# Input quantisation split around the first up-projection pass, with more slots for up weights

## The diff under test

Tiles 0 to 3 are quantised ahead of the up-projection, tiles 4 to 7 at steps 1, 8, 15 and 22 of its first pass. The transforms of x tiles 5 and 6 follow the last output weight row. The sums get a third slot for their later chunks and run through chunks 3 to 31 first, then 0 to 2; chunks 0 and 1 stay in their slots and are not loaded a second time. The second loading of `w_up` has six slots, four of which can be filled before the sums end.

```diff
+F_AFTER = (1, 3, 5, 8, 11)
+F_LOAD = (2, 4, 6, 9, 12, 14, 15)
+EARLY = 4
+LATE = {4: 1, 5: 8, 6: 15, 7: 22}
...
-    for j in range(7):
-        seq += [("o", 2 * j), ("o", 2 * j + 1), ("f", j)]
-    return seq + [("o", 14), ("o", 15)]
+    for h in range(NH):
+        seq.append(("o", h))
+        if h in F_AFTER:
+            seq.append(("f", F_AFTER.index(h)))
+    return seq + [("f", 5), ("f", 6)]
...
-        fx = [at(8192 * t, D) for t in range(7)] + [at(114688, D)]
+        fx = [at(o, D) for o in (0, 8192, 65536, 184448, 32768, 40960, 49152,
+                                 114688)]
         fm = at(57344, D)
-        fc_ = at(65536, D)
+        fc_ = at(16384, D)
         xq = at(73728, NCH * T, BF16)
         bob = at(90112, D)
         q16 = [at(122880 + 4096 * i, D, F16) for i in range(2)]
-        fa = [at(172032 + 2048 * i, 512) for i in range(2)]
+        fa = [at(24576 + 2048 * i, 512) for i in range(2)]
+        absd = at(102400, D, BF16)
...
-        wst = [at(o, D) for o in (155648, 163840, 147456)]
+        wst = [at(o, D) for o in (155648, 163840, 147456, 106496, 65536,
+                                  184448, 176256)]
...
+        def xqb(t, k):
+
+            return (4 + t % 2 * 2 if t < EARLY else 6) + k
...
+        def place(kind, j):
+            if kind == "ua":
+                return (0, 1)[j % 2] if j < 8 else (0, 1, 6)[(j - 8) % 3]
+            if kind == "uq":
+                return (0, 1, 2, 3, 4, 5)[j % 6]
+            return (2, 0, 1)[(j + (32 if kind == "dq" else 0)) % 3]
+
+        def sum_of(s):
+
+            return s + 3 if s < 29 else (0, 1, 2)[s - 29]
+
+        def chunk(kind, j):
+            return wst[place(kind, j)][:, :]
+
+        def here(kind, j):
+
+            k = place(kind, j)
+            if kind == "uq" and j < 2:
+                kind, j = "ua", 29 + j
+            return d_ws[k].sem, d_ws[k][kind, j]
...
-                if kind == "o" and n >= 2 and n % 2 == 0:
-                    t = n // 2 - 1
+                if kind == "o" and n in F_LOAD:
+                    t = F_LOAD.index(n)
...
-            for s in range(128):
-                r = before(s)
-                if r is None and s >= 32:
-                    gp.wait_ge(p_z.sem, p_z[("z", 7), 3])
-                elif r is not None and r // 32 % 2 == 0:
-                    gp.wait_ge(a_w.sem, a_w["abs", r // 64, r % 32])
-                elif r is not None:
-                    j = r % 32
-                    gp.wait_ge(a_w.sem, a_w["sgn", r // 64, j])
-                    if r < 64:
-                        d_pk[j % 4].dma(gp.dma_start(
-                            out=wup_park[j], in_=upsb[j % 4][:, :]), j)
-                d_ws[slot(s)].dma(gp.dma_start(
-                    out=wst[slot(s)][:, :],
-                    in_=(wup_d if s < 64 else wdn_d)[s % 32]), s)
+
+            def load(kind, j, src):
+                k = place(kind, j)
+                d_ws[k].dma(gp.dma_start(out=wst[k][:, :], in_=src),
+                            (kind, j))
+
+            for s in range(32):
+                if s == 10:
+                    gp.wait_ge(v_at.sem, v_at["cl", NH - 1])
+                elif s >= 2:
+                    gp.wait_ge(a_w.sem, a_w["abs", 0, s - 2 if s < 10
+                                            else s - 3])
+                load("ua", s, wup_d[sum_of(s)])
+
+            def park(j):
+                gp.wait_ge(a_w.sem, a_w["sgn", 0, j])
+                d_pk[j % 4].dma(gp.dma_start(
+                    out=wup_park[j], in_=upsb[j % 4][:, :]), j)
+
+            for j in range(2, NFCH):
+                if j == 2:
+                    gp.wait_ge(p_z.sem, p_z[("f", 6), 3])
+                elif j == 3:
+                    gp.wait_ge(a_s.sem, a_s["z", 7])
+                    gp.wait_ge(v_s.sem, v_s["z", 7])
+                elif j < 6:
+                    gp.wait_ge(v_z.sem, v_z["q", j - 2])
+                else:
+                    park(j - 6)
+                load("uq", j, wup_d[j])
+
+            for j in range(32):
+                if j == 0:
+                    park(26)
+                elif j == 1:
+                    for i in range(27, 31):
+                        park(i)
+                elif j == 2:
+                    park(31)
+                else:
+                    gp.wait_ge(a_w.sem, a_w["abs", 1, j - 3])
+                load("da", j, wdn_d[j])
+            for j in range(32):
+                if j < 3:
+                    gp.wait_ge(a_w.sem, a_w["abs", 1, 29 + j])
+                else:
+                    gp.wait_ge(a_w.sem, a_w["sgn", 1, j - 3])
+                load("dq", j, wdn_d[j])
...
-            for it in _outs():
+            for it in _outs()[:-2]:
                 if it[0] == "o":
                     out_proj(it[1])
                 else:
                     had(it)
             flip_band()
+            had(("f", 5))
             had(("m", 0))
-            flipq(0)
+            had(("f", 6))
             had(("z", 7))
-            for t in range(1, 7):
+            for t in range(EARLY):
                 flipq(t)
             wsum(0)
-            flipq(7)
 
 
             p = p_f
-            te.wait_ge(a_z.sem, a_z["xq", NT - 1, 1])
             for b in range(8):
                 claim(b)
+
             def up_proj(n):
                 q = n // NFCH
                 b = n % 3
                 claim(b)
+                if n % NFCH == 0:
+                    te.wait_ge(a_z.sem, a_z["xq", 2 * q + 1, 1])
...
+                if n - 4 in LATE.values():
+                    flipq({c: t for t, c in LATE.items()}[n - 4])
...
-                if t + 1 < NT:
+                if t + 1 < EARLY:
                     residual(t + 1)
                 var(t)
-                if t + 1 < NT:
+                if t + 1 < EARLY:
                     biggest(t + 1)
                 quant(t)
...
-            low_item(("o", 0))
-            low_item(("o", 1))
-            for j in range(7):
-                low_item(("f", j))
-                if j >= 1:
-                    butterfly(("f", j - 1), fx[j - 1])
-                low_item(("o", 2 * j + 2))
-                low_item(("o", 2 * j + 3))
-            butterfly(("f", 6), fx[6])
+            for it in _outs()[:-2]:
+                low_item(it)
+                if it[0] == "f" and it[1] >= 1:
+                    butterfly(("f", it[1] - 1), fx[it[1] - 1])
+            low_item(("f", 5))
+            butterfly(("f", 4), fx[4])
             ve.wait_ge(d_bo.sem, d_bo["all"])
             ve.wait_ge(p_at.sem, p_at["o", NH - 1])
             for ns in range(4):
@@ -1210,6 +1271,8 @@
             low_mean()
             for k in range(4):
                 add_band(k)
+            low_item(("f", 6))
+            butterfly(("f", 5), fx[5])
             ve.wait_ge(d_bp.sem, d_bp["all"])
             butterfly(("m", 0), fm)
             residual(0)
@@ -1217,9 +1280,10 @@
             z7 = slot_of(("f", 7))
             low(halves(("z", 7))[1][:, :], z7[:, :], ("z", 7))
             norm(0)
+            butterfly(("f", 6), fx[6])
             norm(1)
             butterfly(("z", 7), fx[7])
-            for t in range(2, NT):
+            for t in range(2, EARLY):
                 norm(t)
...
+                for t, c in LATE.items():
+                    if n == c:
+                        residual(t)
+                    if n == c + 1:
+                        biggest(t)
+                    if n == c + 2:
+                        var(t)
+                    if n == c + 3:
+                        quant(t)
+                if n == 30:
+                    worth()
+                if n == 32:
+                    ve.wait_ge(a_w.sem, a_w["sgn", 0, NFCH - 1])
...
             def wabsum(m, j):
-                s = 64 * m + j
-                se.wait_ge(d_ws[slot(s)].sem, d_ws[slot(s)][s])
+
+                kind = "ua" if m == 0 else "da"
+                w = chunk(kind, j)
+                out = w
+                se.wait_ge(*here(kind, j))
+                if m == 0 and 29 <= j < 31:
+                    out = absd[:, :]
+                    if j == 30:
+                        se.wait_ge(a_w.sem, a_w.seen["abs", 0, 29])
                 a_w.up(se.activation(
-                    wst[slot(s)][:, :], wst[slot(s)][:, :], ACT.Abs,
+                    out, w, ACT.Abs,
...
-            high(("o", 0))
-            high(("o", 1))
-            for j in range(7):
-                if j >= 1:
-                    blocks(("f", j - 1))
-                high(("f", j))
-                high(("o", 2 * j + 2))
-                sums(1)
-                high(("o", 2 * j + 3))
+            for it in _outs()[:-2]:
+                high(it)
+                if it[0] == "f":
+                    if it[1] >= 1:
+                        blocks(("f", it[1] - 1))
+                    sums(1)
+            high(("f", 5))
+            blocks(("f", 4))
+            sums(2)
+            mean_high()
+            sums(1)
+            high(("f", 6))
```

(121 more changed lines are left out.)

## The program it belongs to

```python
q, k, v = heads(x @ wq + bq), heads(x @ wk + bk), heads(x @ wv + bv)
probs = softmax(q @ k.T / sqrt(128) * mask)      # strided mask: every tenth row is not constant
x = layernorm(x + probs @ v @ wo + bo)
def act_quant(x):                                # per token, 8 bits
    s = 127 / clip(max(abs(x), -1), 1e-5); return clip(round(x * s), -127, 127) / s
def weight_quant(w):                             # ternary; the scale needs all of w
    s = clip(mean(abs(w)), 1e-5); return clip(round(w / s), -1, 1) * s
def hbitlinear(x, w):
    return act_quant(fwht(x)) @ weight_quant(w).T   # fwht: Walsh-Hadamard transform
h = square(relu(hbitlinear(x, w_up)))            # w_up: 4096 x 2048
x = layernorm(x + hbitlinear(h, w_down))         # w_down: 2048 x 4096
```

## Baseline

| | before |
|---|---|
| measured time, median of 3 (range) | 1397.18 us (1396.7 to 1397.46) |
| profiled execution: time, span of its slowest core | 1400.88 us, 1399.2 us |
| TensorE busy, share of the span | 71% |
| VectorE, ScalarE busy | 58%, 57% |
| chain that ended last: TensorE, DMA, VectorE, ScalarE | 39%, 28%, 11%, 11% |

### Its profile

One profiled execution on the slowest core, in us unless ns is written; L12 is line 12 of the kernel. 1 busy time (PEld: TensorE's weight loads), 2 busy tenths in 40 slices (PEclk: granted clock), 3 DMA queues, 4 the chain that ended last, 5 costly groups with the idle time before them and its releaser, 6 DMA issues.

```text
span 1399.2 us, 21680 instructions; the slowest of 8 cores (1377.2 to 1399.2 us)
## 1 busy us (share of the span) xinstructions
PE 999.6 (71%) x7475; PEld 656.8 (47%) x7475; DVE 811.4 (58%) x1120; ACT 796.2 (57%) x1034; POOL 137.6 (10%) x245
## 2 busy tenths in 40 slices
PE   2762655545666669943146665999999999999996
PEld 0221655445656524422034444776766664444442
DVE  0002767556884468968354444777786899454234
ACT  2225887567775566736666654676764651524731
POOL 1101011110000000000112221101000000100000
PEclk9996777676777889976559998999999999999998
DMA  9998899998759989842658987887883752945314
GB/s 283 336 341 271 290 329 330 294 301 228 211 170 303 337 289 310 314 151 98 238 197 283 300 295 249 276 275 257 295 291 108 265 186 72 350 151 181 121 64 177
DMA packets 63819, 343.42 MB, mean 245 GB/s; under 512 B 7760, under 2 KB 8016, under 8 KB 34384
## 3 DMA queue, kind: packets, MB, share of 16 engines
q0 software_dynamic: 32656, 202.13, 42.4%
q1 hardware_dynamic: 31056, 139.91, 30.8%
HBM read 324.71 MB, written 17.83 MB: 245 GB/s over the span
## 4 chain that ended last, share of the span: by engine, by line
PE 39%; DMA 28%; DVE 11%; ACT 11%; issue 10%; POOL 1%; DVEq 0%; ACTq 0%; SPq 0%; POOLq 0%
PE pb L812 16%; DMA mem<-x_far 14%; PE pb L748 9%; DMA mem<-wup 8%; PE pb L763 5%; DVE mem L840 4%; DMA mem<-wv 3%; ACT mem L1436 3%; PE pb L678 3%; ACT mem L1422 2%; DMA mem<-xo_t 2%; ACT mem L1551 2%; PE pb L535 2%; PE pb L539 2%; PE pb L537 1%
## 5 line engine op out<-in xcount | busy, mean ns | idle before, releaser
L535 PE MATMUL pb<-mem 128*128 128x104 bf16 (+3 forms) x992 | 211.4, 259 | 176.6 <-DVE mem L840 167.2
L748 PE MATMUL pb<-mem 128*128 128x256 bf16 x2048 | 255.8, 284 | 46.5 <-ACT mem L1551 38.0
L748 PEld LDWEIGHTS pb<-mem 128*128 128x128 fp8e4 x2048 | 206.2, 102 | 94.3 <-issue 54.0
L840 DVE SCALAR_TENSOR_TENSOR mem<-mem 128x2048 bf16<-128x2048 f32 (+2 forms) x82 | 176.5, 2164 | 125.7 <-ACT mem L1436 125.3
L812 PE MATMUL pb<-mem 128*128 128x512 fp8e4 x1024 | 221.5, 379 | 0.0
L537 PE MATMUL pb<-mem 128*128 128x104 bf16 (+3 forms) x992 | 212.0, 260 | 0.0
L539 PE MATMUL pb<-mem 128*128 128x104 bf16 (+3 forms) x992 | 211.4, 259 | 0.0
L535 PEld LDWEIGHTS pb<-mem 128*128 128x128 bf16 x992 | 120.3, 121 | 194.0 <-issue 187.4
L1551 ACT ACTIVATE mem<-mem 128x2048 fp8e4<-128x2048 f32 x64 | 127.7, 1999 | 107.8 <-DVE mem L1085 104.7
L1422 ACT ACTIVATE mem<-mem 128x1440 f32<-128x1440 f32 x80 | 112.4, 1406 | 120.6 <-DMA mem<-x_far 120.4
L1436 ACT ACTIVATE mem<-mem 128x2048 bf16<-128x2048 f32 (+2 forms) x81 | 145.8, 1804 | 54.1 <-DMA mem<-wv 32.2
(11 more groups left out here) (148 smaller groups left out, 1157.2 us busy)
## 6 DMA issues: line engine op xcount, KB each, us to landing
mem<-wup POOLq DMA_DIRECT2D x64, 1024.0 KB, 8.3
mem<-wdn POOLq DMA_DIRECT2D x64, 1024.0 KB, 7.3
mem<-x_far POOLq DMA_DIRECT2D x80, 720.0 KB, 9.5
mem<-wup_park SPq DMA_DIRECT2D x96, 256.0 KB, 4.8
mem<-wq SPq DMA_DIRECT2D x16, 1024.0 KB, 11.8
mem<-wk_t SPq DMA_DIRECT2D x16, 1024.0 KB, 9.9
mem<-wv SPq DMA_DIRECT2D x16, 1024.0 KB, 9.2
mem<-wo SPq DMA_DIRECT2D x16, 1024.0 KB, 7.3
```

The costliest lines, as they stand in the source:

```text
L535: te.matmul(out, lh, rh, start=first, stop=False, skip_group_check=skip)
L748: mm = te.matmul(pb[b][:, 0:256], ups[n % 4][:, cc * 128:(cc + 1) * 128], xq[:, q * 4096 + cc * 256:q * 4096 + cc * 256 + 256], start=(cc ...
L840: v_s.up(ve.scalar_tensor_tensor(dst, src, 1.0, halves(it)[0][0:dst.shape[0], 0:dst.shape[1]], AX.bypass, AX.subtract), it)
```

## Forecast, written ahead of the run

The prediction took waits for up-weight slots to bound the sums and first pass. About 20 us from sums and output stage plus 18 in the pass made 38 us off 1397.18: 1360 us, range 1343 to 1377.

## On the chip

Change in run time: -1.5%.

The changed kernel takes 1377.7 us (median of 4, 1370.03 to 1380.48) against 1396.94 us for the kernel before: a ratio of 0.9851, 95% interval 0.9815 to 0.9888. It is faster by some 20 us, half of the 38 forecast; the median lies 0.7 us above the upper end of the stated range, 1377 us, and the ratio just inside it (1377 to the 1397.18 that the prediction started from is 0.9856). All times and ratios here are of executions in the fast state; those in which the cores of a die ran some per cent longer at a lower granted clock are left out. The profiled execution took 1370.03 us and was the fastest of the four; the cores' spans (1352.9 to 1368.4 us, mean 1361.6) lay 24.7 us under those of before on the mean (1386.3).

A forecast was written before the change was run, and what follows sets the result against it.

The forecast's parts named there:

- The pass: First up-projection pass: some 28 chunks at 4.3 us, 120 us, plus about 8 us tail, replacing 149; about 18 us gained.
- 4.3 us for a chunk: First pass: a chunk with its parking store is 1.31 MB, taking 4.3 us at 307 GB/s.
- said to fit in the DMA's time: First pass: four late tiles add about 16 us on ScalarE beside 63.9 us of signs, within the DMA's time.
- The sums: End of the weight sums: a third slot gives 3.5 to 4 us per chunk for 4.7, ending near 697 us.
- 13 sums left at 650 us: Weight sums: some 13 chunks remain at 650 us, each sped up by the third slot.
- the step that failed: Output stage: with two x tiles less ahead of its last weight, it gives perhaps 4 us more.
- the other side: Strongest way to a slower kernel: the pass loses the 20 us gained, about 1404 us; slower has chance 0.04.
- The feared lockstep of late tiles and rounding: First pass: they wait for each other in ScalarE's and VectorE's fixed order, 5.5 us a step, pass 176 us.
- The later passes: Passes after the first up-projection pass: bound by TensorE, they keep the gain.

## Looking back

### Why the prediction was right in its direction and wrong in its size

**Main cause.** The kernel became faster because up-weight chunks are loaded into six slots ahead of the first up-projection pass and through it. With three slots and all else of the change kept, the kernel took 1.0032 of the time before, against 0.9851 with six: the pass, from the end of the weight sums to the first parked chunk read back, went from 135.2 to 158.0 us (means over the cores). With six slots but the tiles, the output order and the number of sum slots as before, the kernel took 0.9788, with a pass of 126.9 us against 146.9. The rounding of the chunks on VectorE, which before waited 69.0 us in 27 waits for its loads on one core, waits for none in the changed kernel. The Trainium skill says under "Perfetto Trace Analysis", Optimization Strategy, that the same gap repeating on the engine that should be saturated can mean there isn't enough SBUF or PSUM for the next tile. The repeated waits of up to 5.0 us and their going with more slots agree, though the gaps stood on VectorE, which was busy only 8.47 of 20 us there.

**The pass.** The prediction took 4.3 us for a chunk, from 1.31 MB with its parking store at 307 GB/s, and forecast some 128 us; it was 135.2 us. That more slots shorten the pass until the DMA engines are full was right, and the term was mis-sized in two ways that work against each other. First, 307 GB/s was read at a DMA share of 0.91, which is 337 at a full share: the engines moved 332 at shares of 0.96 to 1.00. The Trainium skill gives about 358 GB/s per core as the limit of HBM ("DMA: Bandwidth & Descriptors", Specifications). From 720 to 780 us the changed kernel's cores moved 315 to 341 in each 20 us, below it, but in the kernel with six slots and the tiles and output order as before one core moved 371 from 700 to 720 us, so for a single core's stretch the figure is no ceiling here. Second, the four tiles quantised in the pass were said to fit in the DMA's time. They did not: with all eight tiles ahead the pass took 127.8 us, 7.4 less. There the DMA does set the step: three quarters of the chain that ended last, from 715 to 831 us, are parking stores (the first lines below). In the changed kernel no transfer lies on this chain from 703 to 810 us, on any core; it passes from ScalarE to TensorE and VectorE and back (the second lines: 1638 is the signs, 1683 a late tile's squares, 811 the up-projection, 826 the transforms of its output, 767 a late tile's transposes). No engine alone sets the step: ScalarE's relu waits 27.1 us for TensorE's up-projection, and VectorE 49.0 us for the relu.

```profile
753.46 13.51 DMA wup_park<-mem
...
767.05 2.01 ACT mem L1638
...
769.61 13.28 DMA wup_park<-mem
```

```profile
745.19 1.99 ACT mem L1683 x2
...
747.87 1.99 ACT mem L1638
...
750.00 3.23 PE pb L811 x16
753.23 2.08 PE pb L826 x8
755.30 0.89 PE pb L767 x16
```

**The sums.** The prediction took the whole stretch up to the total of the weight sums, 714.58 us on one core, as held up by two load slots, and gave a third slot some 16 us. The gain was 18.9 us (70.8 for 89.7 from the first residual), but the number came near in part by luck. In the kernel before, the last sum ends 12.3 us ahead of the total (means over the cores), and the last tiles' squares and quantisation stand between them; in the changed kernel the total follows the last sum by 0.1 us. The chain before, then after (lines 1517 and 1605 are the sums, 1593 and 1604 tile work, 1071 and 1136 the total):

```profile
700.23 2.00 ACT mem L1517 x2
702.23 1.90 ACT mem L1593 x2
...
711.25 1.02 ACT mem L1604
...
714.58 0.19 DVE mem L1071
```

```profile
698.55 0.07 ACT mem L1605
700.37 0.19 ACT mem L1605
700.66 0.20 DVE mem L1136
```

So 12.2 us of the gain are tile work that no longer stands behind the last sum, and 6.6 are the sums ending earlier. The prediction did not price the first, which goes with the order: four tiles ahead of the pass in place of eight, and two sums per tile in place of four; no run separates the two from the kernel before. Nor were 13 sums left at 650 us: on that core 11 start after it. The third slot does count where the sums end the stretch: with two slots in the otherwise changed kernel it took 79.7 us, with three 70.8. A kernel with two slots and all eight tiles ahead, which takes the sums two per tile, needed 76.5 us, 13.2 less than before without a third slot.

**The output stage, the step that failed.** The prediction gave 4 us for "the shorter output stage, with two x tiles less ahead of its last weight". Up to the band, which every tile needs, the stage took 115.5 us in place of 110.7, and from there to the first residual 28.4 in place of 23.0: 10.2 us lost, and more behind. The order alone does shorten the stage: with the x tiles loaded at the old points, it took 109.8 us with two of them moved behind the last weight and 115.5 with all among the weights. But the change also loads them later, and ScalarE waited 22.1 us for x tiles on one core in place of 8.7; and with the third sum slot taken away the stage was 2.7 us shorter. What the order gains there it loses behind. With the x tiles put back among the output weights, loads included, and all else kept, the kernel took 0.9728, against 0.9851: 15.1 us less over the four stretches, of which 5.1 lie between band and residual and 9.5 in the sums. There tile 6's butterfly on VectorE had held the banks that tile 7's transform needs; ScalarE waited 7 us for tile 7 in place of 1.85 and could not take the next sum, and it had one sum more left to take. The prediction counted work moved off TensorE and VectorE and did not follow where it landed: on the chain of band, mean and first tiles, which was already the critical one.

**The split of the tiles**, the change's largest edit, is worth nothing that these runs resolve: with all eight tiles ahead the kernel took 0.9847, against 0.9851. The split made the stretch up to the sums' end 5.6 us shorter and the pass 7.4 us longer.

**The sum and the other side.** Forecast were 20 us up to the sums' end and 18 in the pass; measured were 18.9 less 10.2, and 11.7. The feared lockstep of late tiles and rounding, 5.5 us a step, did not come: on the profiled core 32 signs started from 704.4 to 828.4 us, 4.0 us apart. The later passes did keep the gain: from the reading of the first parked chunk to the end took 532.1 us, before 533.6.

**What stays open.** The order of ScalarE's sums was not tried alone. Chunks 0 and 1, which stay in their slots and are not loaded again, were kept in every experiment, so their share of the pass's gain is not known; with three slots the pass was no shorter for them (158.0 us, before 146.9). No run joined six slots, the third sum slot, the old output order and all tiles ahead.

### What to carry to other kernels

Where a stage waits for a slot to be emptied, rounded, signed and stored before it loads again, count the slots before anything else: without the three more slots the whole gain was gone here, while splitting the tiles changed nothing that could be measured. Work that is moved off a full stage is not gone; follow where it lands in each engine's fixed order, and look there for banks that it holds and for others' work that queues behind it. Before a stretch is put down to loads, look at what stands last ahead of the mark that ends it: here 12 us of "the sums" were tiles. Marks by stage on every core, summed, agreed with the measured ratios within 2.5 us and showed which part of a mixed change pays and which takes back.

### What was not expected of the hardware

A one-slot difference in the sums shows in an earlier stage: with the third slot for sums the output stage took 115.5 us, with two 112.8, its own loads unchanged (means of one execution each; single cores overlap). A share of DMA time near 0.9 was not a ceiling: 307 GB/s at 0.91 before, 332 at 1.00 after, with the same chunk size on the same queue. And full DMA engines did not mean that the DMA set the pace: in the changed kernel they were busy at 1.00 from 740 to 760 us, and no transfer lay on the chain that ended last there.
